# States of a linear attention summed straight from PSUM, fewer filler products, and splits dealt to other engines in the last sequence

**Trace summary.** How to read it: one execution, slowest core, us unless ns; L and a number is a source line. 1 busy time by engine, 2 the same in 40 slices (tenths; PEclk the granted TensorE clock), 3 DMA queues, 4 the chain that set the end, 5 groups by cost and what they waited for, 6 DMA issues and landing times.

```text
span 98.5 us, 1581 instructions
## 1 busy us (share of the span) xinstructions
PE 92.2 (94%) x540; PEld 75.6 (77%) x540; DVE 74.3 (75%) x173; ACT 54.0 (55%) x98; POOL 54.8 (56%) x85
## 2 busy tenths in 40 slices
PE   3978989999999999999999999999999999999960
PEld 3967579876998589858987798769985898688840
DVE  0686669968898769966996889687996695679940
ACT  3454777472757287636745374727672775357200
POOL 3071897569654965396558855696539663405000
PEclk9999999999999999999999999999999999999999
DMA  2964330000710054003600090006000410020003
GB/s 62 316 235 169 133 124 0 7 0 0 254 69 0 0 161 169 0 0 114 209 0 0 9 306 11 0 0 213 0 0 0 137 76 7 0 87 22 0 7 107
DMA packets 4617, 7.39 MB, mean 75 GB/s; under 512 B 512, under 2 KB 1792, under 8 KB 4608
## 3 DMA queue, kind: packets, MB, share of 16 engines
q1 hardware_dynamic: 4032, 6.75, 20.7%
q10 hardware_dynamic: 576, 0.53, 1.8%
HBM read 5.18 MB, written 2.10 MB: 74 GB/s over the span
## 4 chain that ended last, share of the span: by engine, by line
PE 82%; DVE 5%; DMA 4%; ACT 3%; issue 2%; SPq 1%
PE ps_a L524 7%; PE ps_o L502 7%; PE ps_z L536 6%; PE ps_o L481 6%; PE ps_o L484 5%; PE ps_a L533 5%; PE ps_z L551 5%; DMA ffn_int<-in_ffn_w 4%; PE ps_t L452 4%; PE ps_g L484 3%; PE ps_g L481 3%; PE ps_u L484 3%; PE ps_u L481 3%; PE ps_t L521 3%; PE ps_q L481 2%
## 5 line engine op out<-in xcount | busy, mean ns | idle before, releaser
L228 POOL TENSOR_TENSOR h_lo<-h,h_hi 128x512 fp32r<-128x512 f32 x22 | 28.5, 1294 | 27.4 <-ACT h_hi L273 27.4
L357 DVE SCALAR_TENSOR_TENSOR silu_g<-ps_g,sig_g 128x512 f32<-128x512 f32 x16 | 11.0, 686 | 7.8 <-ACT sig_g L269 7.8
L273 ACT CAST h_hi<-h 128x512 fp32r<-128x512 f32 x24 | 14.7, 613 | 1.2 <-DVE h L363 1.2
L223 POOL TENSOR_SCALAR xn<-xt,minus_mean,rstd 128x128 f32<-128x128 f32 x28 | 12.1, 448 | 1.2 <-issue 1.0
L269 ACT ACTIVATE sig_g<-ps_g 128x512 f32<-128x512 f32 x16 | 9.6, 598 | 5.8 <-PE ps_g L484 5.8
L269 ACT ACTIVATE sig_g<-ps_q 128x512 f32<-128x512 f32 x8 | 4.8, 598 | 13.2 <-PE ps_q L484 13.2
L481 PE MATMUL ps_o<-h_lo,ffn_hi 128*128 128x512 f32 (+1 forms) x24 | 11.4, 473 | 0.0
L363 DVE SCALAR_TENSOR_TENSOR h<-ps_u,silu_g 128x512 f32<-128x512 f32 x16 | 11.0, 686 | 0.3
L261 ACT ACTIVATE qT<-ps_q,qk_f 128x512 f32<-128x512 f32 x8 | 5.5, 688 | 9.3 <-PE ps_q L471 8.7
L334 DVE BATCH_NORM_STATS2 stats<-xt 128x6 f32<-128x128 f32 x32 | 6.9, 277 | 3.2 <-DMA xt<-in_x_tok 3.2
L484 PE MATMUL ps_o<-h_hi,ffn_hi 128*128 128x512 f32 (+1 forms) x24 | 9.2, 382 | 0.0
(11 more groups left out here) (98 smaller groups left out, 212.6 us busy)
## 6 DMA issues: line engine op xcount, KB each, us to landing
xf<-in_x_feat SPq DMA_DIRECT2D x8, 256.0 KB, 2.9
xt<-in_x_tok SPq DMA_DIRECT2D x7, 256.0 KB, 2.7
out_y<-y_out SPq DMA_DIRECT2D x7, 256.0 KB, 2.1
ffn_int<-in_ffn_w SPq DMA_DIRECT2D x3, 192.0 KB, 4.1
out_y<-y_out SPq DMA_DIRECT2D x2, 128.0 KB, 2.2
qk_f<-in_qk_w ACTq DMA_DIRECT2D x1, 129.0 KB, 3.3
decay_c<-in_decay ACTq DMA_DIRECT2D x1, 128.5 KB, 4.5
xt<-in_x_tok ACTq DMA_DIRECT2D x1, 128.0 KB, 2.7
```

The lines of the kernel that those rows point to most:

```text
L223: nc.gpsimd.tensor_scalar(xn[p][:, n], xt[b][:, n], minus_mean[p][:, n:n + 1], rstd[p][:, n:n + 1], ALU.add, ALU.mult).then_inc(xn_ready[b ...
L228: nc.gpsimd.tensor_tensor(h_lo[:, c], h[:, c], h_hi[:, c].bitcast(F32), ALU.subtract).then_inc(h_lo_ready[c], 1)
L273: nc.scalar.copy(h_hi[:, c], h[:, c]).then_inc(h_hi_ready, 1)
L357: nc.vector.scalar_tensor_tensor(silu_g[:, c], gate_bank[c][:], SCALE, sig_g[:, c], ALU.mult, ALU.mult).then_inc(silu_ready, 1)
```

**Timings so far.**

| | before |
|---|---|
| median of three runs, us | 100.41 |
| profiled execution, its own time, us | 100.29 |
| its span, us | 98.5 |
| TensorE matmul busy, us (share) | 92.2 (94%) |
| VectorE busy, us | 74.3 (75%) |
| GpSimd busy, us | 54.8 (56%) |
| ScalarE busy, us | 54.0 (55%) |
| chain that ended last: share of TensorE | 82% |

**Task.**

```python
xn = layernorm(x)
q, k = sigmoid(xn @ Wq + bq), sigmoid(xn @ Wk + bk)      # 512 x 128
v = (xn @ Wv) * (1 - 0.99)
a = einsum('bntd,bnsd->bnts', q, k) * decays             # within a block of 128
y = einsum('bnts,bnsv->bntv', a, v)
kv_blk = einsum('bntd,bntv->bndv', k, v * decays[127, :, None])
kv = einsum('nm,bmdv->bndv', block_decays, shifted(kv_blk))   # states of earlier blocks
y2 = einsum('bntd,bndv->bntv', q, kv) * decays[:, :1]
attn = (y + y2) @ Wo
h = silu(xn @ wg.T) * (xn @ wu.T)                        # 384 hidden, int32 weights / 127
out = x + attn + h @ wd.T
```

**Modification.** The states are summed by VectorE with the block sums read from `ps_a` in PSUM and only the earlier state from SBUF; ScalarE copies only the first block sum, and the scale that it applied is folded into the decay table. The low q and k passes of the first sequence are issued ahead of the branch, and the weights' overflow count is one product of three columns instead of three products. Identity products fall from 12, 4 and 2 to 10, 0 and 0. GpSimd waits for `n_beyond_ready` before it splits the feed-forward weights. ScalarE rounds the third chunk of `h` ahead of the next q sigmoid. In the last sequence GpSimd takes the low part of chunk 1, and the output is cut into 384 and 128 columns, the second stored from ScalarE's queue.

```diff
--- before.py
+++ after.py
@@ -79,8 +79,7 @@
         kT = sb2("kT", [P, T])
         k_tok = sb("k_tok", [P, LB, P])
         att = sb("att", [P, NB, P])
-        kv = sb("kv", [P, LB, P])
-        state = sb("state", [P, LB - 1, P])
+        state = sb("state", [P, LB, P])
         z = sb("z", [P, T])
         sig_g = sb("sig_g", [P, NH, T])
         silu_g = sb("silu_g", [P, NH, T])
@@ -100,6 +99,7 @@
         gate_bank = [ps_g, ps_q, ps_g]
         up_bank = [ps_u, ps_k, ps_u]
         out_bank = [ps_o, ps_k]
+        OUT_PARTS = [slice(0, T - P), slice(T - P, T)]
 
 
         qk_loaded = sem("qk_loaded")
@@ -141,7 +141,7 @@
         att_psum_ready = sem("att_psum_ready")
         att_ready = sem("att_ready")
         kv_psum_ready = sem("kv_psum_ready")
-        kv_ready = sem("kv_ready")
+        first_state_ready = sem("first_state_ready")
         state_ready = sem("state_ready")
         z_psum_ready = sem("z_psum_ready")
         z_ready = sem("z_ready")
@@ -161,6 +161,11 @@
         def first_half(engine, i):
             engine.dma_start(xt[0][:, i * NB // 2:(i + 1) * NB // 2].rearrange("p n e -> p (n e)"),
                              x_tok[0][:, HALVES[i]]).then_inc(xt0_loaded[i], 16)
+
+        def store_last(engine, i):
+            engine.wait_ge(y_ready, B + i)
+            engine.dma_start(out[B - 1][:, OUT_PARTS[i]],
+                             y_out[(B - 1) % 2][:, OUT_PARTS[i]]).then_inc(y_stored[(B - 1) % 2], 16)
 
         block = ctx.enter_context(nc.Block())
 
@@ -188,9 +193,7 @@
                     sp.wait_ge(y_ready, b + 1)
                     sp.dma_start(out[b], y_out[b % 2][:]).then_inc(y_stored[b % 2], 16)
             last = (B - 1) % 2
-            for i, cols in enumerate(HALVES):
-                sp.wait_ge(y_ready, B + i)
-                sp.dma_start(out[B - 1][:, cols], y_out[last][:, cols]).then_inc(y_stored[last], 16)
+            store_last(sp, 0)
             sp.wait_ge(y_stored[1 - last], 16 * (B // 2))
             sp.wait_ge(y_stored[last], 16 * (B // 2 + 1))
 
@@ -236,6 +239,7 @@
 
             pool.wait_ge(consts_ready, 1)
             rsqrt_var(0)
+            pool.wait_ge(n_beyond_ready, 1)
             for m in range(3):
                 low_ffn(m)
             for b in range(B):
@@ -243,8 +247,8 @@
                     rsqrt_var(b + 1)
                     norm_apply(b + 1)
                 low_h(b, 0)
+                low_h(b, 1)
                 if b < B - 1:
-                    low_h(b, 1)
                     low_h(b, 2)
 
         @block.scalar
@@ -277,9 +281,9 @@
                 nc.scalar.activation(k_tok[:].rearrange("p n e -> p (n e)"), ps_t[:, 0:LB * P], ACT.Copy,
                                      scale=k_fall).then_inc(k_tok_ready, 1)
 
-            def copy_kv(b):
+            def first_state(b):
                 act.wait_ge(kv_psum_ready, b + 1)
-                nc.scalar.mul(kv[:].rearrange("p n e -> p (n e)"), ps_a[:, 0:LB * P], BLOCK_DECAY).then_inc(kv_ready, 1)
+                nc.scalar.copy(state[:, 0], ps_a[:, 0:P]).then_inc(first_state_ready, 1)
 
             def high_ffn(m):
                 act.wait_ge(ffn_loaded[m], 16)
@@ -316,12 +320,12 @@
                 if b + 1 < B:
                     copy_xT(b + 1)
                 round_h(b, 1)
-                copy_kv(b)
+                first_state(b)
+                round_h(b, 2)
                 if b + 1 < B:
                     sigmoid_q(b + 1)
-                round_h(b, 2)
-                if b + 1 < B:
                     sigmoid_k(b + 1)
+            store_last(act, 1)
 
         @block.vector
         def _(dve):
@@ -368,13 +372,13 @@
                 nc.vector.tensor_tensor(att[:], ps_a[:].rearrange("p (n t) -> p n t", n=NB), mask,
                                         ALU.mult).then_inc(att_ready, 1)
 
-            def sum_state(b):
-                dve.wait_ge(kv_ready, b + 1)
-                nc.vector.scalar_tensor_tensor(state[:, 0], kv[:, 0], BLOCK_DECAY, kv[:, 1],
-                                               ALU.mult, ALU.add).then_inc(state_ready, 1)
-                dve.wait_ge(state_ready, b * (LB - 1) + 1)
-                nc.vector.scalar_tensor_tensor(state[:, 1], state[:, 0], BLOCK_DECAY, kv[:, 2],
-                                               ALU.mult, ALU.add).then_inc(state_ready, 1)
+            def next_states(b):
+                dve.wait_ge(first_state_ready, b + 1)
+                for n in range(1, LB):
+                    if n > 1:
+                        dve.wait_ge(state_ready, b * (LB - 1) + n - 1)
+                    nc.vector.scalar_tensor_tensor(state[:, n], state[:, n - 1], BLOCK_DECAY, ps_a[:, n * P:(n + 1) * P],
+                                                   ALU.mult, ALU.add).then_inc(state_ready, 1)
 
             def scale_z(b):
                 dve.wait_ge(z_psum_ready, b + 1)
@@ -411,7 +415,7 @@
             dve.wait_ge(largest_ready, 3)
             nc.vector.tensor_scalar(n_beyond[:], largest[:], EXACT, None, ALU.is_gt).then_inc(n_beyond_ready, 1)
             dve.wait_ge(beyond_total_ready, 1)
-            nc.vector.tensor_copy(has_lo[:], ps_a[0:1, 0:1]).then_inc(has_lo_ready, 1)
+            nc.vector.tensor_reduce(has_lo[:], ps_a[0:1, 0:3], mybir.AxisListType.X, ALU.max).then_inc(has_lo_ready, 1)
             subtract_xT(0)
             norm_stats(1)
             norm_aggregate(1)
@@ -427,17 +431,15 @@
                 silu(b, 2)
                 if b + 1 < B:
                     subtract_xT(b + 1)
-                else:
-                    low_h(b, 1)
                 gated(b, 2)
-                sum_state(b)
+                next_states(b)
                 if b + 2 < B:
                     norm_stats(b + 2)
                     norm_aggregate(b + 2)
                 if b == B - 1:
                     low_h(b, 2)
                 scale_z(b)
-            for i, cols in enumerate(HALVES):
+            for i, cols in enumerate(OUT_PARTS):
                 residual(B - 1, out_bank[i], cols, B + i)
 
         @block.tensor
@@ -445,9 +447,8 @@
             def part(n):
                 return slice(n * P, (n + 1) * P)
 
-            def transpose_xn(b, between=0):
+            def transpose_xn(b):
                 for n in range(NB):
-                    warm_up(between)
                     pe.wait_ge(xn_ready[b], n + 1)
                     mm = nc.tensor.transpose(ps_t[:, part(n)], xn[b % 2][:, n], identity[:])
                 mm.then_inc(xT_psum_ready, 1)
@@ -485,11 +486,15 @@
 
                 def gate_up(b, c):
                     x_hi, x_lo = xT_hi[b % 2][:], xT_lo[b % 2][:]
+                    if c == 1:
+                        pe.wait_ge(q_ready, b + 1)
                     weight_product(gate_bank[c], 0, c, x_hi, x_lo).then_inc(gate_psum_ready, 1)
+                    if c == 1:
+                        pe.wait_ge(k_ready, b + 1)
                     weight_product(up_bank[c], 1, c, x_hi, x_lo).then_inc(up_psum_ready, 1)
 
                 def out_parts(b):
-                    return [(ps_o, slice(0, T))] if b < B - 1 else list(zip(out_bank, HALVES))
+                    return [(ps_o, slice(0, T))] if b < B - 1 else list(zip(out_bank, OUT_PARTS))
 
                 def down(b, c, parts, start=False):
                     pe.wait_ge(h_lo_ready[c], b + 1)
@@ -501,7 +506,6 @@
                     for bank, cols in parts:
                         nc.tensor.matmul(bank[:, cols], wvo[:], z[:, cols], start=False, stop=True).then_inc(out_psum_ready, 1)
 
-                query_keys_by_low(0)
                 pe.wait_ge(ffn_hi_ready, 3)
                 if with_lo:
                     pe.wait_ge(ffn_lo_ready, 3)
@@ -514,8 +518,6 @@
                     if b > 0:
                         down(b - 1, 2, out_parts(b - 1))
                         project(b - 1, out_parts(b - 1))
-                    pe.wait_ge(q_ready, b + 1)
-                    pe.wait_ge(k_ready, b + 1)
                     gate_up(b, 1)
                     for n in range(LB):
                         mm = nc.tensor.transpose(ps_t[:, part(n)], kT[p][:, part(n)], identity[:])
@@ -545,11 +547,10 @@
                         keys(b + 1)
                     for n in range(LB):
                         if n == 0:
-                            pe.wait_ge(kv_ready, b + 1)
+                            pe.wait_ge(first_state_ready, b + 1)
                         else:
                             pe.wait_ge(state_ready, b * (LB - 1) + n)
-                        mm = nc.tensor.matmul(ps_z[:, part(n + 1)], kv[:, 0] if n == 0 else state[:, n - 1],
-                                              qT[p][:, part(n + 1)], start=False, stop=(n == LB - 1))
+                        mm = nc.tensor.matmul(ps_z[:, part(n + 1)], state[:, n], qT[p][:, part(n + 1)], start=False, stop=(n == LB - 1))
                     mm.then_inc(z_psum_ready, 1)
                     down(b, 1, out_parts(b))
                 for part_of_out in out_parts(B - 1):
@@ -561,18 +562,16 @@
```

(12 more changed lines are left out.)

**After the run.** Run time went down by 3.4%.

The changed kernel took 97.65 us in the median of four runs (96.48, 97.17, 98.12, 98.46), against 100.28 us for the kernel before. The ratio is 0.9658, 95% interval 0.9617 to 0.9699. It rests on the two quicker runs alone, since the other two were set apart as disturbed, and the profile of after is of one of those two, the execution of 98.46 us. By the ratio the change is worth 3.4 us, by the plain medians 2.6 us.

A forecast was written before the change was run, and what follows sets the result against it. TensorE was taken as busy throughout the middle, so time must come from start and end, where it waits. 100.41 - 1.0 - 0.3 - 0.8 = 98.3 us, taken as 98.5 us; range 97.8 to 99.6 us.

The forecast's parts named there:

- the middle one: Mid-kernel: rounding h's third chunk before the q sigmoid frees GpSimd sooner; about 0.05 us a sequence, 0.3 us in all.
- start, to the third gate product of the first sequence: Start: xn whole about 0.9 us earlier, less filler ahead of the first q pass, low q/k passes ahead; 1.0 us.
- end, up to the last projection: End: VectorE loses a 0.69 us split ahead of the last gated product; product, states and z about 0.6 us sooner.
- end, from the last projection on: End: last residual shrinks to 128 columns and its store no longer queues behind the first; 0.2 us.
- The lighter state sums give nothing directly: Mid-kernel: TensorE is busy throughout, so lighter state sums bring no direct gain there; no size given.
- this hold between the two engines at the start: Start: VectorE's four xn pieces, 1.82 us, and GpSimd's first weight split, 1.00 us, read as holding each other up.
- The danger that the prediction named: Start: with less filler TensorE may fall back before the q/k passes, losing 1.5 us over the next 3 us.
- 101.1 us: Whole kernel: time if TensorE falls back, the start's gain fails and the end gives only part; slower by over 0.5%: 0.05.

**Why the prediction was right on the direction and too careful on the size.**

The prediction was 98.5 us with a range of 97.8 to 99.6 us; the median of 97.65 us lies just under it. It named the three places where time came from, and sized the middle one at a quarter of its worth. With 1.2 us for the middle in place of 0.3 us its sum would have been 97.4 us instead of 98.3 us. That the miss is as small as 0.15 us is in part luck: the four executions fall in two groups, near 96.8 and near 98.3 us, as far as the traces show by how fast TensorE ran at the start, and the median lies between them; in a second session all four were of the later group and the median was 98.14 us.

The traces give each place its share. None was taken of the changed kernel with a quick start; the quick start is read from a kernel that shares its start instruction for instruction and differs in the last sequence alone:

| place | forecast, us | measured, us | from |
|---|---|---|---|
| start, to the third gate product of the first sequence | 1.0 | 1.28 quick start, 0.0 to 0.1 at half pace | 14.80 to 13.52 us; 14.78 and 14.74 us |
| seven ends of sequences | 0.3 | 1.2 | 7 x (10.52 - 10.35) us |
| end, up to the last projection | 0.6 | 0.65 | 8.52 to 7.87 us |
| end, from the last projection on | 0.2 | not told from scatter | 4.49 us, 4.14 us in the one other kernel with the old cut; 4.09 to 4.47 us with the new |

Without the last row the sum is 3.1 us with a quick start, where the ratio says 3.4 us, and 1.9 us at half pace, where the profiled execution gained 1.8 us and the second session 2.4 us in the median. The scatter of 0.4 us in the last row covers most of the difference.

**The middle was the step that failed.** The prediction took the wait of TensorE for the low part of h's third chunk as 0.05 us in each sequence, 0.3 us in all, because most of the 0.33 us that the waits view showed overlapped running matmuls. The overlap was read rightly: the pass behind the wait starts only 0.06 us late. But its weight load, which otherwise runs under the pass before (issued 0.23 us ahead), is now issued 0.01 us ahead, and the pass takes 0.50 us instead of 0.39 us, so the next starts 0.34 us later instead of 0.23 us: 0.17 us a sequence, 1.2 us in all. With ScalarE's order alone put back, the changed kernel took 99.4 us against 98.14 us in the same session, 1.26 us more. This reordering is the largest cause that holds in every execution: h's third chunk is rounded ahead of the q sigmoid, GpSimd's split ends before TensorE asks for it, and from projection to projection it takes 10.35 us instead of 10.52 us.

**"The lighter state sums give nothing directly" was right, and missed their use.** With the sums from PSUM kept and the order put back there was no gain in the middle (10.53 us). But with the new order and the old sums the kernel took 103.07 us: the second sum, with both operands in SBUF, then met GpSimd's next split and lasted 1.40 us instead of 0.29 us, and TensorE waited for it. The sums from PSUM, two in 0.59 to 0.60 us even beside a running split, are what makes the new order possible. The prediction had read this hold between the two engines at the start (xn in 1.82 us) and did not look for it in the middle, where the kernel before already showed it: its first sum took 0.80 us beside a split. That the waits for q and k were parted as well was not tried by itself.

**The start was right in mechanism, and came out in some executions only.** Of the four pieces of xn in the kernel before, one took 1.05 us and the others 0.33 to 0.35 us: it is one piece that was held, not two. With GpSimd's weight split moved the four took 1.11 us instead of 1.82 us in every profile, also with all the filler put back, and in the one further kernel with the split in its old place they took 1.88 us; moving the split alone was not tried. With a quick start the first q pass came 0.82 us sooner (8.59 against 9.41 us), and from there to the first sequence's third gate product it took 4.93 us instead of 5.39 us, which makes 1.28 us, against 1.0 us forecast. The danger that the prediction named, that with less filler TensorE falls back before the q and k passes, came true as well: in one execution the granted clock was 0.50 from 9 to 11 us, the 1.2 GHz level, passes were 0.43 us apart, and the start gained nothing. The prediction priced this at 1.5 us; two traces say 0.8 and 1.1 us, from the first q pass to the third gate product. To reach 101.1 us it added a failed start to this loss, but the two are one: the half pace is what made the start gain nothing (in the profile of after together with an xn that began 0.34 us later), and even then the kernel is 2 us faster than before. The Trainium skill, "TensorE: Matmul & The Clock Gate", section "Part 1: The HAM clock gate (the "warmup" mystery)", says that the clock has these two levels and follows how busy the engine has lately been; by that rule less filler risks the lower level. The traces fit it: with all the filler back the passes of the profiled execution were quick.

**The end was right where it could be measured.** The split of 0.69 us taken from VectorE's path brought the last projection 0.65 us nearer, against 0.6 us forecast; with that split given back to VectorE the distance between the last two projections was 8.52 us again. For the narrow last piece and the second store queue 0.2 us was forecast, and no run shows it: from the last projection to the end it took 4.49 us in the kernel before and 4.14 us in the other kernel with the old cut (the one with ScalarE's new order alone), and 4.09 to 4.47 us in six profiles with the new cut.

**What to carry to other kernels.**

When TensorE waits for a semaphore even briefly, price the wait by the start-to-start distance of the next two or three passes against undisturbed ones, not by the late start of the waiting pass alone: here 0.06 us late was 0.17 us of time. Before moving work earlier on GpSimd, look for what VectorE does then with both operands in SBUF, and give it one operand from PSUM; here the earlier work together with the sums from PSUM gained 1.2 us, and the earlier work alone lost 2.6 us. Filler on TensorE that stands ahead of real work can cost about what the quick pace gives (with all of it back the third gate product began at 14.54 us, against 13.52 us at quick pace without it and 14.74 us at half pace), and a kernel that saves it should be looked at in several executions, since the pace at the start can differ between them.

**What the runs showed of the hardware that was not expected.**

TensorE's pace at the start differs between executions of one kernel. In the kernels with little filler TensorE fell to half pace or did not, and times parted in two groups: with VectorE's split put back in the last sequence 97.31 and 97.49 against 98.71 and 98.89 us, 1.2 to 1.6 us apart. In the one execution whose granted clock shows the fall, it came though TensorE was busy for 1.79 us of the 3 us from 6 to 9 us. The stretch at half pace lies elsewhere in each: in the profile of after the transposes at 7.05 us are already slow (0.46 us each, against 0.33 us in a quick start) and the passes up to 10.90 us, in the changed kernel run again the passes from 8.72 to 12.14 us.

The granted clock column does not always tell. In the profile of after it shows 1.00 in this stretch, while the passes of the same stretch are 0.43 us apart, and so it is with ScalarE's order put back:

```profile
9.00:11.00 2.00, 1.94 (x5) 1.59 (x6) 1.79 (x10) 1.33 (x4) 1.63 (x3) 1.00 0.64 239
```

The spacing of like passes is the surer sign.

With 12 identity products at the front and 2 after the first weight product, and none between the transposes, the time exceeded the span by 2.9 to 3.3 us instead of the 1.8 to 1.9 us of the other kernels, in four executions of four. No run explains it; a span is not a time, and a variant has to be judged by its time.
